# Two decoder layers on eight cores: a new order at the start and at the end of the cross attentions, filler matmuls in TensorE's waits, PSUM copies shared by two engines, and two sums of squares on ScalarE

**Profile.** One profiled execution on the slowest core, in us unless ns is written; L12 is line 12 of the kernel. 1 busy time (PEld: TensorE's weight loads), 2 busy tenths in 40 slices (PEclk: granted clock), 3 DMA queues, 4 the chain that ended last, 5 costly groups with the idle time before them and its releaser, 6 DMA issues.

```text
span 209.4 us, 3971 instructions; the slowest of 8 cores (208.2 to 209.4 us)
## 1 busy us (share of the span) xinstructions
PE 172.7 (82%) x1484; PEld 100.7 (48%) x1484; DVE 116.9 (56%) x320; ACT 132.5 (63%) x208; POOL 83.5 (40%) x202
## 2 busy tenths in 40 slices
PE   7998989879777999899299996995269999897864
PEld 2375566658366544343057563432035544332643
DVE  0457887763344997653241748551756987621142
ACT  7676687366465497676338397886637388583450
POOL 8038888259960352348504003839200323110000
PEclk9999999999999999999859999799959999999699
DMA  5911000039977000000000000029000000000000
GB/s 136 241 63 13 3 7 4 5 111 260 172 153 214 11 0 3 0 0 5 9 5 0 0 0 0 3 85 142 2 3 0 0 3 2 0 3 0 0 0 25
DMA packets 7298, 8.81 MB, mean 42 GB/s; under 512 B 3401, under 2 KB 5065, under 8 KB 7273
## 3 DMA queue, kind: packets, MB, share of 16 engines
q1 hardware_dynamic: 6137, 5.75, 11.8%
q0 software_dynamic: 992, 2.36, 5.5%
q10 hardware_dynamic: 144, 0.39, 0.7%
HBM read 7.48 MB, written 0.98 MB: 40 GB/s over the span
## 4 chain that ended last, share of the span: by engine, by line
PE 61%; DVE 23%; ACT 9%; issue 5%; DVEq 0%
PE ps L659 11%; DVE mx L1374 7%; PE ps L589 6%; PE ps L616 5%; PE ps L949 3%; ACT probs L1125 3%; PE ps L768 3%; PE ps L811 2%; PE ps L471 2%; PE ps L604 2%; PE ps L623 2%; PE ps L817 2%; PE ps L627 2%; PE ps L696 2%; PE ps L825 1%
## 5 line engine op out<-in xcount | busy, mean ns | idle before, releaser
L1125 ACT ACTIVATE probs<-ps 128x1024 f32<-128x1024 f32 (+1 forms) x48 | 45.7, 954 | 14.5 <-PE ps L637 8.4
L1374 DVE TENSOR_REDUCE mx<-ps 128x1 f32<-128x512 f32 x64 | 40.5, 684 | 10.6 <-PE ps L589 10.5
L589 PE MATMUL ps<-ks_c,qc 128*128 128x512 bf16 x64 | 22.3, 386 | 1.3 <-DVE mx L1374 0.7
L392 POOL CAST nat<-mx 128x4 bf16<-128x4 f32 x16 | 3.2, 201 | 48.5 <-DVE mx L1374 48.5
L659 PE MATMUL ps<-probs,v_c 128*32 128x256 f32 x256 | 19.6, 389 | 1.0 <-ACT probs L1125 0.5
L616 PE MATMUL ps<-qc,ks_c 128*128 128x256 bf16 x128 | 19.3, 273 | 0.0
L1390 DVE RECIPROCAL rden<-ps 128x8 f32<-128x8 f32 x20 | 4.1, 206 | 26.9 <-PE ps L768 26.8
L471 PE MATMUL ps<-mask_qk,identb 128*128 128x512 bf16 x58 | 15.7, 424 | 0.0
L616 PEld LDWEIGHTS ps<-qc,ks_c 128*128 128x128 bf16 x128 | 11.4, 98 | 4.6 <-issue 2.5
L1381 DVE TENSOR_REDUCE mx<-ps 128x2 f32<-128x512 f32 x16 | 11.0, 688 | 3.2 <-PE ps L606 2.5
L659 PE MATMUL ps<-probs,v_a 128*32 128x256 f32 (+1 forms) x192 | 11.2, 352 | 1.6 <-ACT probs L1125 1.5
(11 more groups left out here) (298 smaller groups left out, 396.5 us busy)
## 6 DMA issues: line engine op xcount, KB each, us to landing
chk<-ctx_all SPq DMA_DIRECT2D x1, 1344.0 KB, 16.8
ks_c<-parts_k_c POOLq DMA_DIRECT2D x8, 128.0 KB, 4.7
chk<-x_all SPq DMA_DIRECT2D x1, 1024.0 KB, 9.0
parts_k_c<-parts_ck POOLq DMA_DIRECT2D x2, 384.0 KB, 3.4
f2w<-w_f SPq DMA_DIRECT2D x1, 576.0 KB, 5.2
f1w<-w_f SPq DMA_DIRECT2D x1, 512.0 KB, 7.3
ks_c<-parts_k_c POOLq DMA_DIRECT2D x8, 64.0 KB, 6.6
wa<-w_a ACTq DMA_DIRECT2D x1, 384.0 KB, 5.6
```

The lines of the kernel that those rows point to most:

```text
L589: return nc.tensor.matmul(o, pair_of(h)[base:base + n, qt * P:(qt + 1) * P], k_stack[k][base:base + n, h * SC:(h + 1) * SC], start=True, s ...
L1125: nc.scalar.activation(o[:, :, 0:n], slot[:, :, 0:n], ACT.Exp, scale=SCALE, bias=eps_col[:, 2:3] if c.kind == "hyper" else 0.0).then_inc(A ...
L1374: return nc.vector.tensor_reduce(mx[:, f:f + 1], src, AX.X, ALU.max, negate=True)
```

**Timings so far.**

| | before |
|---|---|
| time, median of 3 runs | 211.46 us (211.3 to 211.54) |
| time of the profiled execution | 211.26 us |
| its span on the slowest core | 209.4 us (208.2 to 209.4 over the cores) |
| busy: PE / DVE / ACT / POOL | 172.7 / 116.9 / 132.5 / 83.5 us |
| the chain that ended last: PE / DVE / ACT / issue | 61% / 23% / 9% / 5% |

**Task.**

```python
x = x + diff_attention(ln(x))      # a0: causal, 32 query heads of width 8, 8 key heads
x = x + cross_attention(ln(x), ctx)  # c0: 16 heads, 512 keys, softmax, @ Wo + bo
x = x + binary_ffn(ln(x))          # f1: 128 -> 512 -> 128, gelu
x = x + hyperbolic_attention(ln(x))  # a1: 16 heads; log map in, exp map out
x = x + cross_attention_mlp(ln(x), ctx)  # c1: as c0, then relu(o @ W1 + b1) @ W2 + b2
x = x + swiglu(ln(x))              # f2: 128 -> 384 -> 128

def _project(x):                   # in the log map and at the end of a1
    sp = jnp.clip(x[..., 1:], -8.0, 8.0)
    x0 = jnp.sqrt(1.0 + jnp.sum(sp ** 2, axis=-1, keepdims=True) + EPS)
    return jnp.concatenate([x0, sp], axis=-1)
```

**Modification.**

- Start: ScalarE loads the table of the square root first and zeroes only part of `qs` (columns from 2560 on; VectorE zeroes the others). TensorE issues 16 filler matmuls where it issued 25. The projection of the context's keys moves behind the transposes of the first norm, that of its values behind the first batches of a0. VectorE casts the masks and sums the lambdas after its split of the projection.
- Cross attentions: other places for some products, turns and normalisations, and waits on the evacuation of the group before.
- Filler matmuls: `NORM_WARM` of a1 goes from 15 to 12 and of c1 from 8 to 20; `TURN_WARM`, `TAIL_WARM` and three further places are new.
- In `f1` and `f2` the two halves of `xT`, and in c0, a1 and c1 the two halves of `oT`, go through two banks, one copied by ScalarE and one by VectorE.
- In a1 the squares of the log map and of the exp map's last sum, and the sum in each of the three, are made by ScalarE (Square with an accumulator), tile by tile; VectorE clips tile by tile.

```diff
@@ -54,11 +54,15 @@
 SAFE_SQUARES = (0.9 * CLAMP / SCALE) ** 2
-WARM = dict(a0=25, a1=18, c1=6)
+WARM = dict(a0=16, a1=18, c1=6)
 STACK_BANK = (1, 2, 3, 0)
 GRAMS = (0, 21, 4)
-NORM_WARM = dict(f1=5, a1=15, c1=8, f2=6)
+NORM_WARM = dict(f1=5, a1=12, c1=20, f2=6)
+TURN_WARM = dict(c0=2, f1=2, a1=4, c1=2, f2=2)
+TAIL_WARM = dict(c0=0, a1=2, c1=2)
 PIECE = 256
+ZEROS = 2560
+HALVES = ("f1", "f2")
 BATCHES = ([("k", 0, 0), ("k", 0, 1)] + [("q", u, i) for u in (0, 1) for i in range(4)]
...
@@ -100,7 +104,7 @@
     c.unit_fills = 6 if kind == "causal" else 4
     c.fills = c.units * c.unit_fills
     c.lead = 6 if kind == "causal" else 5.2
-    c.turn_lag = 0.6
+    c.turn_lag = 0.2 if kind == "cross" else 0.6
     c.pool_splits = kind == "cross"
     c.turn_at = 3.4 if c.pool_splits else 1.2
...
@@ -129,8 +134,9 @@
     for g in range(c.groups):
         first = c.spg * (g + 1)
         if c.kind == "cross":
-            products += [(first + kt, g, (kt,)) for kt in range(c.key_tiles)]
-            turns.append((first + c.key_tiles + (1.5 if g == c.groups - 2 else 0), g))
+            late = {0: 1, 1: 1.1} if g == c.groups - 2 else {}
+            products += [(first + late.get(kt, kt), g, (kt,)) for kt in range(c.key_tiles)]
+            turns.append((first + c.key_tiles + {1: 2, 2: 1.5}.get(g, 0), g))
         else:
             products.append((first, g, tuple(range(c.key_tiles))))
...
@@ -483,12 +494,22 @@
                     pe.wait_ge(tail_a0["add"], n + 1)
                     x = x_gen if r else x_res
                 else:
+                    pe.wait_ge(N["xn"], TILES * n + (1 if k in HALVES else TILES))
+                    x = x_res if k == "c1" else xn
+                if k in HALVES:
+                    nc.tensor.transpose(bank(7)[:, 0:P], x[:, 0, :], ident).then_inc(N["tp"], 1)
                     pe.wait_ge(N["xn"], TILES * (n + 1))
-                    x = x_res if k == "c1" else xn
-                for j in range(TILES):
-                    last = nc.tensor.transpose(bank(7)[:, j * P:(j + 1) * P], x[:, j, :], ident)
-                last.then_inc(N["tp"], 1)
-                pe.wait_ge(N["xT"], n + 1)
+                    nc.tensor.transpose(bank(6)[:, 0:P], x[:, 1, :], ident).then_inc(N["tp"], 1)
+                else:
+                    for j in range(TILES):
+                        last = nc.tensor.transpose(bank(7)[:, j * P:(j + 1) * P], x[:, j, :], ident)
+                    last.then_inc(N["tp"], 1)
+                if k == "a0" and r == 0:
+                    pe.wait_ge(ld["second"], 16 * 3)
+                    project_ctx_keys(0, 4)
+                if r == 0:
+                    keep_warm(1, TURN_WARM.get(k, 0))
+                pe.wait_ge(N["xT"], turned(k, r)[1])
             def project_a0(r=0):
...
@@ -667,10 +688,12 @@
                 if k == "a0":
                     for b in range(c.early):
                         batch_pe(b, r)
+                    if r == 0:
+                        project_ctx_values(0, 5)
                     pe.wait_ge(A["order"], 3 * (r + 1))
                     pe.wait_ge(A["order_late"], 17 * r + 3)
...
@@ -750,7 +773,9 @@
                                 pe.wait_ge(flag_of["gram"], 2)
                             if i == 0:
                                 pe.wait_ge(A["v_in"], (16 * 8 if k == "a0" else 1) * (r + 1))
-                            if i >= 2:
+                            if c.kind == "cross" and 1 <= i < c.groups - 1:
+                                pe.wait_ge(A["av_ev"], g0 + i)
+                            elif i >= 2:
                                 pe.wait_ge(A["av_ev"], g0 + i - 1)
                             if c.kind == "cross" and i == c.groups - 1:
...
@@ -758,6 +783,8 @@
                         if kts[-1] == c.key_tiles - 1:
                             last.then_inc(A["av"], 1)
                     else:
+                        if i == c.groups - 1 and k != "a0":
+                            keep_warm(1, 2)
                         pe.wait_ge(A["av_ev"], g0 + i + 1)
                         if max_turned:
...
@@ -775,16 +802,23 @@
                 n = base + r
                 if k == "a0" and r == 0:
                     alphas_pe(0, c.fills)
+                keep_warm(1, TAIL_WARM.get(k, 0))
                 pe.wait_ge(A["o_add"] if k == "a0" else A["o_nrm"], counts(k, r + 1)[2])
-                for j in range(TILES):
-                    last = nc.tensor.transpose(bank(0)[:, j * P:(j + 1) * P], o_all[:, j, :], ident)
-                last.then_inc(T["o_tp"], 1)
+                if k == "a0":
+                    for j in range(TILES):
+                        last = nc.tensor.transpose(bank(0)[:, j * P:(j + 1) * P], o_all[:, j, :], ident)
+                    last.then_inc(T["o_tp"], 1)
+                else:
+                    nc.tensor.transpose(bank(0)[:, 0:P], o_all[:, 0, :], ident).then_inc(T["o_tp"], 1)
+                    nc.tensor.transpose(bank(7)[:, 0:P], o_all[:, 1, :], ident).then_inc(T["o_tp"], 1)
+                if k != "a0":
+                    keep_warm(2, 2)
                 if k == "c1":
                     return
                 if k == "a0" and r == 0:
                     alphas_pe(1, c.fills)
                 wt = dict(a0=wa0[:, W_A0["proj"]:W_A0["proj"] + D], c0=w_c0[:, D:2 * D], a1=w_h[:, 3, :])[k]
-                pe.wait_ge(T["o_ev"], n + 1)
+                pe.wait_ge(T["o_ev"], n + 1 if k == "a0" else 2 * (n + 1))
                 for j in range(TILES):
                     last = nc.tensor.matmul(bank(1)[:, j * P:(j + 1) * P], oT[:, j * P:(j + 1) * P], wt, start=True, stop=True)
                 last.then_inc(T["mm"], 1)
@@ -816,6 +850,8 @@
                 for ht in range(tiles):
                     nc.tensor.matmul(bank(ht)[:, 0:S], w1[:, ht * P:(ht + 1) * P], src, start=True, stop=True)\
                         .then_inc(ffn["up"], 1)
+                if k == "c1":
+                    keep_warm(3, 2)
                 mlp_out_pe(k, tiles, w2)
...
@@ -947,12 +983,9 @@
             pe.wait_ge(ini["eps"], 4)
             for _ in range(WARM["a0"]):
                 nc.tensor.matmul(bank(0), ones_b[:, 0:P], ones_b, start=True, stop=True)
-            pe.wait_ge(ld["second"], 16 * 2)
-            project_ctx_keys(0, 4)
             pe.wait_ge(ld["a0"], 16)
             norm_pe("a0")
             project_a0()
-            project_ctx_values(0, 5)
             pe.wait_ge(ini["identb"], 1)
             attention_pe("a0")
...
@@ -1001,8 +1034,8 @@
             def xT_act(k, r=0):
                 N, base = norm[k]
                 n = base + r
-                act.wait_ge(N["tp"], n + 1)
-                o, i = xT[:, :], bank(7)[:, 0:S]
+                act.wait_ge(N["tp"], turned(k, r)[0] + 1)
+                o, i = (xT[:, 0:P], bank(7)[:, 0:P]) if k in HALVES else (xT[:, :], bank(7)[:, 0:S])
                 if k == "a0":
                     o, i = o.rearrange("f (p j) -> f j p", j=TILES), i.rearrange("f (j p) -> f j p", j=TILES)
@@ -1141,10 +1174,11 @@
             def tail_act(k, r=0):
                 T, base = tail[k]
                 n = base + r
-                act.wait_ge(T["o_tp"], n + 1)
-                nc.scalar.activation(oT[:, :], bank(0)[:, 0:S], ACT.Copy).then_inc(T["o_ev"], 1)
+                act.wait_ge(T["o_tp"], base + r + 1 if k == "a0" else 2 * base + 1)
+                n = S if k == "a0" else P
+                nc.scalar.activation(oT[:, 0:n], bank(0)[:, 0:n], ACT.Copy).then_inc(T["o_ev"], 1)
                 if k == "a0":
-                    act.wait_ge(T["mm"], n + 1)
+                    act.wait_ge(T["mm"], base + r + 1)
                     nc.scalar.activation(y_sb[:, :, :].rearrange("p t d -> p (t d)"), bank(1)[:, 0:S], ACT.Copy)\
                         .then_inc(T["mm_ev"], 1)
...
+            def space_norms_act(x, clipped, done):
+
+                for j in range(TILES):
+                    act.wait_ge(hyp["v"], clipped + j)
+                    nc.scalar.activation(sq[:, j, 1:D], x[:, j, 1:D], ACT.Square, accum_out=tok[:, 0, j:j + 1]).then_inc(hyp["e"], 1)
+                act.wait_ge(hyp["e"], done + 1)
+
             def hyper_in_act():
                 for i, (fn, o, s, bias) in enumerate(((ACT.Sqrt, 1, 0, eps_col[:, 1:2]), (ACT.Sqrt, 4, 3, 0.0),
...
-                    act.wait_ge(hyp["v"], i + 1)
+                    if i == 0:
+                        space_norms_act(xn, 1, 1)
+                    else:
+                        act.wait_ge(hyp["v"], i + 2)
                     nc.scalar.activation(tok[:, o, :], tok[:, s, :], fn, bias=bias).then_inc(hyp["e"], 1)
                     if i == 2:
...
                 T, base = tail["a1"]
                 act.wait_ge(T["mm"], base + 1)
-                nc.scalar.activation(sq[:, :, :].rearrange("p j n -> p (j n)"), bank(1)[:, 0:S], ACT.Square).then_inc(hyp["e"], 1)
+                for j in range(TILES):
```

(95 more changed lines are left out.)

**Estimate beforehand.** The six blocks were taken as one dependent path. Terms 0.7 + 1.1 + 1.2 + 0.4 + 0.3 - 0.3 = 3.4 us, less 0.3 us for the table load, gave 208.4 us, range 206.4 to 210.6 us.

**After the run.** New time over old: 0.975, so faster.

| | before | after |
|---|---|---|
| time, median | 211.50 us (211.3 to 211.79, 4 runs) | 206.02 us (205.69 to 207.21, 4 runs) |
| ratio to before | | 0.975 (95% interval 0.9708 to 0.9792) |
| spans of the eight cores | 208.2 to 209.4 us | 202.7 to 204.4 us |

A forecast was written before the change was run, and what follows sets the result against it.

The forecast's parts named there:

- the narrow parts between the blocks: Stretches of the six blocks' dependent path where one engine works and the others wait; the change was said to act there.
- The start: Before a0: a 1.28 us table load and the context's key and value projections leave the path, overlapping; 0.7 us gained.
- The maps: In a1: ScalarE squares with accumulators, overlapped with tile-wise clips, save 0.35 us in two places and 0.4 in the third.
- the way to the other side: In a1, the 1.28 us root-table load falls on the path; if fillers also fail, 212.2 us; slower overall: 0.07.
- c1's MLP: In c1's two MLP layers, fillers close the gap ahead and hold TensorE's clock, perhaps only in part; 1.2 us gained.
- c1's front: Ahead of c1, the 20 filler matmuls save 0.4 us through TensorE's clock.
- The stretch behind c0: Behind c0's end, fillers issued at half clock take back 0.3 us.
- The copies of halves: Over five places, copying the halves gives some 0.3 us.

**Why the prediction was wrong: it found the side, and missed where most of the time was.**

The forecast was 208.4 us (206.4 to 210.6), 3.1 us of gain; measured were 206.02 us, 5.5 us of gain. The main cause of the outcome is in two places: one normalisation of VectorE moved ahead of one maximum in each cross attention (with that edit alone in the kernel before, the attentions c0 and c1 were 0.90 and 1.19 us shorter), and a shorter start (1.92 us), where 25 fillers in place of 16 in the changed kernel cost 1.59 us. Those two make 4.0 us of the 5.3 us by which the end of the last block came earlier in the mean of the cores. The rest of the change gained 3.0 us and lost 1.7 us.

- **No term for the cross attentions: the step that failed.** The prediction called the change one on the narrow parts between the blocks, and gave the attentions nothing. They gave 1.36 + 1.65 us. The line of the diff that gives 2.1 us of it is `c.turn_lag`, 0.6 to 0.2, which only shifts a key in a sorted list. TensorE's transposes of the maxima await the normalisation of the group before, and the trace of before had the wait in sight: 1.03 us of idle time ahead of such a transpose, released by `o_all`.
- **And no term for the attentions' ends.** In the same lists the transposes of c0's second group moved behind the fifteenth of 16 steps. A flag that VectorE computes behind them, and that TensorE reads in its last step, came late, and c0's end took 0.92 us more. With the old order put back at the ends in the changed kernel, both that loss and 0.45 us of gain per attention were gone, and it took 205.9 to 206.0 us, the same.
- **The start: right mechanism, wrong size.** It was counted as 0.7 us, from a table load and two projections that leave the path, and was 1.92 us. The rows it was read from are the slowest core's, which in the start was the earliest of the eight: its 25 fillers took 6.96 us, core 0's 7.65 and core 2's 8.52. The fillers, named in no term, held the first transposes back on the seven others: with 25 of them in the changed kernel its first score matmul came 1.59 us later, with the context's projections in their old places 0.72 us later. The table load was not put back alone. Before, with that load on the way, the norm was ready only at 8.5 us, so fewer fillers alone could not have brought the transposes, now at 6.3 to 7.5 us, ahead of that.
- **The maps: a gain of 1.1 us was counted, a loss of 0.5 us came.** The squares with accumulators gave 0.54 us in the exp map (0.75 us counted) and the stage with the log map gave 0.25 us (0.35 counted), or 0.15 us with the added fillers taken out. The table load of 1.28 us that had run in idle time fell behind the squares, and cost 1.32 us: with the root's table loaded ahead of them the kernel took 204.53 us. The prediction had described exactly this as the way to the other side, but took 0.3 us off for it. The trace of before had an example of it: at the start the load for the first root (6.09 us) stood behind a zeroing copy of 3.61 us that runs without it, and right ahead of the root. The Trainium skill, "ScalarE: Activation LUTs", in its section "Table sets: the hidden batching unit", says that a compiler pass puts a load before every activation that needs one; the trace agrees, and shows the load behind the two squares rather than ahead of them. The same page, in "What ACT_TABLE_LOAD costs", gives about 1.28 us for the load itself, which is what every load here took, and about 2.66 us for a whole switch of tables with a drain; here the switch cost 1.32 us, with 0.02 us of idle time ahead of the load and 0.01 us behind it.
- **c1's MLP: 1.2 us was counted, and the mean was 0.32 us.** The mechanism was right: with the added fillers taken out, four of eight cores ran the MLP at 1.2 GHz in part, with them none, and the kernel took 207.94 us. But before, in the profiled execution, it had hit only cores 2 and 3 (1.3 us each), and the slowest core was one of them; the other six had nothing to win there.
- **c1's front: 0.4 us counted, 0.20 us measured.** Without the added fillers the stage was 0.36 us longer. Behind the exp map TensorE stood at 1.2 GHz for 6.8 us on all eight cores before, for 3.4 us on all with the change, and for 6.8 or 10.2 us without the added fillers.
- **The stretch behind c0: 0 us was counted (some of the copies' 0.3 us against 0.3 us for fillers at half clock), and 0.94 us came.** With the swap of normalisation and maximum alone, and none of the copies or fillers, this stretch was already 0.59 us shorter. The added fillers account for 0.12 us: they cost 0.20 us ahead of c0's output projection, where two of them stand on the path, and gave 0.31 us behind it. By the trace's clock records TensorE stood at 1.2 GHz there for 6.8 us on seven cores and 3.4 us on one before, with the change for 3.4 us on seven and 6.8 us on one, with the swap alone for 3.4 us on six of eight, and with the change less its fillers for 3.4 us on four of eight. So part of it probably hangs on when the 3 us in which TensorE does nothing behind c0 (at its branch) come, against the fall and the rise of the clock. This is not shown: why an earlier arrival makes the low stretch shorter was not isolated, nor was what the copies by two engines give here.
- **The copies of halves: 0.3 us counted over five places.** c1's tail and f2, with the norm ahead of it, were 0.09 and 0.20 us shorter, and stayed so with the added fillers taken out. Apart from the new order at c1's end, the halves are what the change has there, but they were not undone alone.

**What to carry to other kernels.**

When a diff moves a key in a sorted schedule, print the old and the new order of each engine and look for the pair that swaps; a wait of 1 us with a short instruction as its releaser is worth more than the engine's share of busy time. Before work that needs no table is put between two functions of different tables, put a one-column call of the second function ahead of it: here the load of 1.28 us then ran in idle time. Read a stage on all cores: the slowest core is slow for its own reasons, and its losses are not those of the others.

**What the runs showed of the hardware that was not expected.**

- `Square` on ScalarE ran right behind `Exp` without a table load, and the load for the root stood behind it (rows at 148.65 to 149.36 us of the kernel after).
- A square with an accumulator is two instructions, 0.27 to 0.31 us for 127 columns and 0.19 to 0.20 us for the reading of the accumulator; two tiles took 0.64 to 0.70 us in the chain, against some 0.85 us for a multiplication and a reduction on VectorE.
- A low clock in c1's MLP hit some cores and spared others that ran the same program: two of eight before, four of eight in the change without its added fillers, and none of 40 in the five profiled kernels that have them. It cost a core that was hit 1.0 to 1.3 us, where the stage takes 2.7.
- TensorE's opening fillers started 0.43 us apart at first and 0.22 us apart later, though the granted clock reads 1.00 from the first microsecond on. How many ran at the slower pace differed from core to core, 6 of the 24 intervals on core 3 and 14 on core 2 before, so that 25 of them took from 6.96 to 8.52 us.
